# Graph convolution with residual layer norm: the node scales made as one 128-row product and turned on VectorE, x split further ahead, the bias as one stacked pass per block

## What was changed

The scales of a half are now made as one accumulation of two fp32r matmuls with 512 columns: the stationary operand holds W1's high and low part side by side, four times over (128 columns), the moving one is x's low and then high part. The result has W1's columns on partitions and the 512 nodes along a row. VectorE turns it by four 32-row transposes into node scales and adds the high and low parts. The same result, high in the upper 64 partitions and its rest in the lower 64, is kept (`nT`) as the moving operand of the bias: one fp32r matmul with b stacked eight times, placed at the start of an earlier unit of work of the block instead of in the last chunk. The reload of x for the bias, W1 transposed and W1 @ b go. The split of x moves nine tiles ahead of its use, with three buffers for the parts; the first two halves are split whole. Several small buffers move.

```diff
+    def x_step(tile):
+        return max(2 * tile - 16, tile - HT)
+    def bias_unit(h):
+        return next(u for u in range(h, UNITS, NB) if first[u] >= pos(8 * h - 4) + 4)
...
 # SyncE
-            def load_last(e):
...
-                sp.dma_start(x_last[:, e % XR], xT_d[e]).then_inc(xl_in[e % XR], 16)
-                while halves < HALVES and x >= burst_at(HT * halves - 10) + 3:
+                while halves < HALVES and x >= burst_at(HT * halves - 14) + 3:
...
 # GpSimd
+            lo_of_half(0)
+            lo_of_half(1)
-            for w in range(-5, TILES + 1):
+            for w in range(-1, TILES + 1):
...
-                if w + 5 < TILES:
-                    lo_of_x(w + 5)
+                if w + 9 < TILES:
+                    lo_of_x(w + 9)
...
 # ScalarE
-            def copy_node(h):
-                act.wait_ge(node_done, h + 1)
...
-                nc.scalar.copy(node[:, h % 2].rearrange("p t k -> p (t k)"), node_ps[h % 2]).then_inc(node_copied, 1)
+            def hi_of_node(h):
+                act.wait_ge(node_done, h + 1)
+                if h >= NR:
+                    act.wait_ge(b_used, bias_count(h - NR))
+                nc.scalar.copy(nT[:, h % NR], node_ps[:]).then_inc(nT_hi_done, 1)
...
-                    act.wait_ge(node_copied, h + 1)
+                    act.wait_ge(node_ready, h + 1)
...
 # VectorE
+            def node_scales(h):
+                dve.wait_ge(node_done, h + 1)
+                dve.wait_ge(nT_hi_done, h + 1)
...
+                turned_node = node_ps[:].rearrange("p (t i n) -> p i t n", t=HT, i=P // SQ)
+                for i in range(P // SQ):
+                    rows = slice(SQ * i, SQ * (i + 1))
+                    nc.vector.transpose(parts[rows].rearrange("p t s k -> p t (s k)"), turned_node[rows, i]
+                                        ).then_inc(node_turned, 1)
...
+                dve.wait_ge(node_turned, P // SQ * (h + 1))
+                nc.vector.tensor_tensor(node[:, h % 2], parts[:, :, 0], parts[:, :, 1], ALU.add
+                                        ).then_inc(node_ready, 1)
+            def lo_of_node(h):
+                dve.wait_ge(nT_hi_done, h + 1)
+                nc.vector.tensor_tensor(nT[P // 2:, h % NR], node_ps[P // 2:], nT[P // 2:, h % NR], ALU.subtract
+                                        ).then_inc(nT_lo_done, 1)
...
+                if x in scales_of:
+                    node_scales(scales_of[x])
+                if x - 2 in scales_of:
+                    lo_of_node(scales_of[x - 2])
...
 # TensorE
             def make_node(h):
-                pe.wait_ge(x_in[h % 2], 16 * (h // 2 + 1))
+                pe.wait_ge(xT_hi_done, HT * (h + 1))
+                pe.wait_ge(xT_lo_done, HT * (h + 1))
                 if h >= 1:
-                    pe.wait_ge(node_copied, h)
-                for t in range(HT):
-                    ins = nc.tensor.matmul(node_ps[h % 2][:, K * t:K * (t + 1)], xT[:, h % 2, P * t:P * (t + 1)],
-                                           w1_sb[:], start=True, stop=True)
-                ins.then_inc(node_done, 1)
+                    pe.wait_ge(nT_hi_done, h)
+                    pe.wait_ge(nT_lo_done, h)
+                    pe.wait_ge(node_turned, P // SQ * h)
+                w1 = w1_hl[:].rearrange("p i s k -> p (i s k)")
+                nc.tensor.matmul(node_ps[:], w1, xT_lo[:, h % XH], start=True, stop=False)
+                nc.tensor.matmul(node_ps[:], w1, xT_hi[:, h % XH], start=False, stop=True).then_inc(node_done, 1)
...
-                if j % 8 == 4 and 1 <= (j + 4) // 8 < HALVES:
-                    make_node((j + 4) // 8)
-                if j == 2 * TILES:
...
-                    nc.tensor.matmul(wb_ps, w1T_sb[:], b_sb[:], start=True, stop=True).then_inc(wb_done, 1)
+                if j % 8 == 3 and (j + 5) // 8 < HALVES:
+                    make_node((j + 5) // 8)
...
-            def bias_term(e):
...
-                pe.wait_ge(xl_in[e % XR], 16 * (e // XR + 1))
-                nc.tensor.matmul(acc[(LAST + e) % ACCS][:], wb[:], x_last[:, e % XR], start=False, stop=False
-                                 ).then_inc(b_used, 1)
+            def bias_term(u):
+                h = bias_at[u]
...
+                pe.wait_ge(nT_hi_done, h + 1)
+                pe.wait_ge(nT_lo_done, h + 1)
+                nc.tensor.matmul(acc[u % ACCS][:], b_hl[:], nT[:, h % NR], start=False, stop=False).then_inc(b_used, 1)
...
-                if u >= LAST and x == first[u] + 8:
-                    bias_term(u - LAST)
+                if x == first[u] + 2 and u in bias_at:
+                    bias_term(u)
```

More of the change, by code:

```diff
@@ L19 @@
 XR = 2
+XH = 3
+NR = 5
+SQ = 32
+SCRATCH = 1024
 LEAD = 22
@@ L23, with graph_norm_kernel @@
 EPS = 1e-05
-def graph_norm_kernel(nc, xT_d, xrow_d, adj_d, W1, W1T, W2, b, out):
+def graph_norm_kernel(nc, xT_d, xrow_d, adj_d, W1, W2, b, out):
     NB = xT_d.shape[0]
-    K = W1.shape[1]
-    F = W2.shape[1] // K
+    F = b.shape[1]
+    K = W2.shape[1] // F
     KB = 512 // F
@@ L51, in graph_norm_kernel @@
     STEPS = 2 * TILES + 4
-    assert F == P and KB == 4 and KA == 8 and KV == 8 and TILES * P == NB * ROWS
+    assert F == P and KB == 4 and KA == 8 and KV == 8 and TILES * P == NB * ROWS and 2 * K == SQ
     base = [sum(CHUNKS[:c]) for c in range(len(CHUNKS))]
@@ L90, in slot, with bias_count @@
         return (tile - base[2]) % TILES if tile >= base[2] else tile + CHUNKS[2]
+    def x_step(tile):
+        return max(2 * tile - 16, tile - HT)
+    x_split_at = {x_step(t): t for t in range(2 * HT, TILES)}
+    assert len(x_split_at) == TILES - 2 * HT
+    def bias_unit(h):
+        return next(u for u in range(h, UNITS, NB) if first[u] >= pos(8 * h - 4) + 4)
+    bias_at = {bias_unit(h): h for h in range(HALVES)}
+    bias_order = sorted(bias_at)
+    def bias_count(h):
+        return bias_order.index(bias_unit(h)) + 1
     with ExitStack() as ctx:
@@ L105, in graph_norm_kernel @@
             w2_lo = early.enter_context(nc.sbuf_tensor("w2_lo", [P, K, F], F32R))
-            xT = early.enter_context(nc.sbuf_tensor("xT", [P, 2, ROWS], F32))
         x_blk = sb("x_blk", [P, XR, QT * F])
-        x_last = sb("x_last", [P, XR, ROWS])
         fin = sb("fin", [P, 2, ROWS])
@@ L114, in graph_norm_kernel @@
         mix_raw = sb("mix_raw", [P, 2, F])
-        xT_hi = sb("xT_hi", [P, 2, ROWS], F32R)
-        xT_lo = sb("xT_lo", [P, 2, ROWS], F32R)
+        xT = sb("xT", [P, 2, ROWS])
+        xT_hi = sb("xT_hi", [P, XH, ROWS], F32R)
+        xT_lo = sb("xT_lo", [P, XH, ROWS], F32R)
         scaled = sb("scaled", [P, 2, KA, F])
@@ L121, in graph_norm_kernel @@
         node = sb("node", [P, 2, HT, K])
[L122 to L125, removed]
+        w1_sb = acc_sb[:, NB - 1, 0:P].rearrange("p (i s k) -> p i s k", s=2, k=K)
+        b_sb = acc_sb[:, NB - 1, P:P + F]
+        w1_hl = sb("w1_hl", [P, P // SQ, 2, K], F32R)
+        b_hl = sb("b_hl", [P, F], F32R)
+        nT = sb("nT", [P, NR, ROWS], F32R)
+        parts = sb("parts", [P, HT, 2, K])
         ident = sb("ident", [P, P])
@@ L137, in graph_norm_kernel @@
         prod = bank[2:6]
-        node_ps = [bank[7][:, HT * K * h:HT * K * (h + 1)] for h in range(2)]
-        wb_ps = bank[7][:, 2 * P:3 * P]
+        node_ps = bank[7]
         turned = [bank[2], bank[3]]
@@ L143, in graph_norm_kernel @@
         w1_in = sem("w1_in")
-        w1T_in = sem("w1T_in")
         b_in = sem("b_in")
@@ L148, in graph_norm_kernel @@
         ident_set = sem("ident_set")
+        w1_hi_done = sem("w1_hi_done")
+        w1_lo_done = sem("w1_lo_done")
+        b_hi_done = sem("b_hi_done")
+        b_lo_done = sem("b_lo_done")
         w2_hi_done = sem("w2_hi_done")
@@ L153, in graph_norm_kernel @@
         node_done = sem("node_done")
-        node_copied = sem("node_copied")
+        nT_hi_done = sem("nT_hi_done")
+        nT_lo_done = sem("nT_lo_done")
+        node_turned = sem("node_turned")
+        node_ready = sem("node_ready")
         prod_done = sem("prod_done")
@@ L166, in graph_norm_kernel @@
         drained = sem("drained")
-        wb_done = sem("wb_done")
-        wb_copied = sem("wb_copied")
         b_used = sem("b_used")
         xb_in = [sem(f"xb_in{s}") for s in range(XR)]
-        xl_in = [sem(f"xl_in{s}") for s in range(XR)]
         o_turned = sem("o_turned")
@@ L197, in load_x @@
                 if h >= 2:
-                    sp.wait_ge(node_done, h - 1)
                     sp.wait_ge(xT_hi_done, HT * (h - 1))
@@ L224, in load_rows @@
                 sp.dma_start(x_blk[:, e % XR], xrow_d[e]).then_inc(xb_in[e % XR], 16)
+            sp.dma_start(w1_sb, W1.rearrange("c (i s k) -> c i s k", s=2, k=K)).then_inc(w1_in, 16)
             load_x(0)
-            sp.dma_start(w1_sb[:], W1).then_inc(w1_in, 16)
             for q in range(4):
@@ L231, in _ @@
             load_x(1)
-            sp.dma_start(w1T_sb[:], W1T).then_inc(w1T_in, 16)
-            sp.dma_start(b_sb[:], b).then_inc(b_in, 16)
```

(110 more changed lines are left out.)

## What the kernel has to compute

```python
node = h @ W1                                  # h is x: 8192 x 16
hw = jnp.einsum('nc,kcf->nkf', h, W2)
x = jnp.einsum('nk,nkf->nf', node, hw)         # "mix", 8192 x 128
x = adj @ x
x = x + node @ b
return jax.nn.relu(x)
# around it: _layernorm(x + _L0_gnn_ref(x, adj, W1, W2, b), axis=-1)
```

## The kernel as it stood

| | before |
|---|---|
| median of 3 runs | 937.03 us (936.26 to 938.0) |
| profiled execution: time, span | 936.83 us, 934.8 us |
| TensorE (PE) busy | 918.0 us, 98% |
| TensorE weight loads (PEld) busy | 752.6 us, 81% |
| VectorE (DVE) busy | 835.7 us, 89% |
| ScalarE (ACT) busy | 724.9 us, 78% |
| GpSimd (POOL) busy | 306.4 us, 33% |
| DMA, mean over the span | 307 GB/s |
| chain of waits that ended last | PE 97%, DVE 1%, ACT 1%, DMA 1% |

### Profiler output for the unedited kernel

The page is one execution under the profiler, slowest core; times in us unless marked ns, Lnnn a source line. Parts: engine busy times, 40 slices in busy tenths (PEclk is TensorE's granted clock), DMA queues, the critical chain, the costliest instruction groups (busy, mean ns, idle before and its releaser), DMA issues.

```text
span 934.8 us, 12924 instructions
## 1 busy us (share of the span) xinstructions
PE 918.0 (98%) x4066; PEld 752.6 (81%) x4066; DVE 835.7 (89%) x1332; ACT 724.9 (78%) x1255; POOL 306.4 (33%) x263
## 2 busy tenths in 40 slices
PE   7899999999999999999999999999999999999996
PEld 5688888888888888888888888888788788788785
DVE  3989999998989898989898989999999999999995
ACT  6978787777778787777777777776877877887883
POOL 4745665554636435346344353221000000000000
PEclk9999999999999999999999999999999999999999
DMA  7267777778787877877777777776999999999990
GB/s 304 69 242 255 260 267 260 251 269 315 279 311 285 302 293 294 302 289 305 287 299 293 298 285 288 299 299 280 417 417 420 412 403 395 411 380 423 401 394 29
DMA packets 46931, 287.12 MB, mean 307 GB/s; under 512 B 5360, under 2 KB 5392, under 8 KB 14096
## 3 DMA queue, kind: packets, MB, share of 16 engines
q1 hardware_dynamic: 44560, 282.11, 78.3%
q10 hardware_dynamic: 2304, 4.20, 1.2%
HBM read 282.09 MB, written 4.19 MB: 306 GB/s over the span
## 4 chain that ended last, share of the span: by engine, by line
PE 97%; DVE 1%; ACT 1%; DMA 1%; issue 0%; SPq 0%; ACTq 0%
PE bank L602 25%; PE bank L604 25%; PE bank L607 25%; PE bank L569 6%; PE bank L570 6%; PE bank L571 6%; PE bank L617 1%; PE bank L545 1%; PE bank L628 1%; DMA scaled<-W 1%; DVE part L439 0%; ACT scaled L332 0%; ACT o_sb L375 0%; SPq L229 0%; DVE lo_ring L420 0%
## 5 line engine op out<-in xcount | busy, mean ns | idle before, releaser
L420 DVE TENSOR_TENSOR lo_ring<-a_ring,hi_ring 128x1024 fp32r<-128x1024 f32 x512 | 619.4, 1239 | 71.6 <-ACT hi_ring L359 68.9
L359 ACT CAST hi_ring<-a_ring 128x1024 fp32r<-128x1024 f32 x512 | 536.0, 1055 | 168.7 <-PE bank L607 155.6
L602 PE MATMUL bank<-hi_ring,mix_lo 128*128 128x512 f32 x1024 | 408.6, 399 | 0.0
L604 PE MATMUL bank<-hi_ring,mix_hi 128*128 128x512 f32 x1024 | 399.3, 390 | 0.0
L607 PE MATMUL bank<-lo_ring,mix_hi 128*128 128x512 f32 x1024 | 315.5, 389 | 0.0
L602 PEld LDWEIGHTS bank<-hi_ring,mix_lo 128*128 128x128 f32 x1024 | 192.6, 188 | 42.7 <-issue 3.4
L604 PEld LDWEIGHTS bank<-hi_ring,mix_hi 128*128 128x128 f32 x1024 | 192.6, 188 | 42.6 <-issue 3.8
L607 PEld LDWEIGHTS bank<-lo_ring,mix_hi 128*128 128x128 f32 x1024 | 192.3, 188 | 41.0
L272 POOL TENSOR_TENSOR scaled<-scaled 128x512 f32<-128x512 f32 x64 | 82.8, 1293 | 319.9 <-DVE lo_ring L420 310.6
L332 ACT ACTIVATE scaled<-bank,node 128x128 f32<-128x128 f32 x512 | 145.4, 367 | 5.0 <-PE bank L571 3.6
L282 POOL TENSOR_TENSOR mix_lo<-mix_raw,mix_hi 128x128 fp32r<-128x128 f32 x64 | 132.4, 2069 | 11.8 <-DVE lo_ring L420 7.6
(11 more groups left out here) (33 smaller groups left out, 239.7 us busy)
## 6 DMA issues: line engine op xcount, KB each, us to landing
a_ring<-adj SPq DMA_DIRECT2D x256, 1024.0 KB, 5.2
xT<-x_cols SPq DMA_DIRECT2D x16, 256.0 KB, 4.9
x_last<-x_cols SPq DMA_DIRECT2D x16, 256.0 KB, 8.1
x_blk<-x_rows SPq DMA_DIRECT2D x16, 256.0 KB, 5.3
out<-o_sb ACTq DMA_DIRECT2D x16, 256.0 KB, 7.4
scaled<-W SPq DMA_DIRECT2D x4, 256.0 KB, 4.3
w_sb<-W SPq DMA_DIRECT2D x1, 8.0 KB, 2.4
w1T_sb<-W1T SPq DMA_DIRECT2D x1, 8.0 KB, 4.7
```

The lines of the kernel that those rows point to most:

```text
L359: nc.scalar.copy(hi_ring[:, x % RING], a_ring[:, i % AR, 2 * (x % 2):2 * (x % 2) + 2]).then_inc(hi_done, 1)
L420: nc.vector.tensor_tensor(lo_ring[:, x % RING], a_ring[:, i % AR, 2 * (x % 2):2 * (x % 2) + 2], hi_ring[:, x % RING], ALU.subtract).then_i ...
L602: nc.tensor.matmul(sums, mix_lo[:, slot(t + n)], hi_ring[:, s, n], start=(x == first[u] and n == 0), stop=False)
L604: nc.tensor.matmul(sums, mix_hi[:, slot(t + n)], hi_ring[:, s, n], start=False, stop=False)
```

## Expected

The prediction took TensorE to bound the kernel, as long as VectorE keeps up. Minus 17 us of TensorE work plus 8 us given back made it 9 to 10 us faster: 927.5 us, within 918 to 937.

## Timing with the edit

Slower: a run takes 0.59% more time than it did.

The changed kernel took 941.45 us (median of 4 runs, 940.91 to 942.99) against 936.64 us: a ratio of 1.0059, with a 95% interval of 1.0046 to 1.0072. It is 0.6% slower, where 1% faster was forecast. The profiled execution took 942.99 us with a span of 941.3 us.

A forecast was written before the change was run, and what follows sets the result against it.

The forecast's parts named there:

- TensorE loses about 17 us of work: Whole kernel: sixteen biases fall from 13.6 to 3.7 us, a gain of 9.9; new scales gain 7 us.
- VectorE's new work costs about 2 us a half: Per half: subtraction about 0.6 us, add at most 0.30, four transposes 0.2 to 0.3 each; 32 us in all.
- 12.6 us net had been forecast for the bias that left it: Last chunk: sixteen biases at 0.85 us, 13.6 us before, leave it; 1 us is taken back for VectorE.
- 4 us are given back in the first chunk, as VectorE reaches its limit: First chunk: four halves add 8 us to VectorE in a stretch with 7% to spare; 4 us taken back.
- 1 us given back in the last chunk, as VectorE comes to 99%: Last chunk: a block falls by 0.85 us, taking VectorE from 94% to about 99%; 1 us back.
- 3 us more at the start and in the tiles ahead of the pairs: Before the pairs: 2 us for a longer start, 1 us more in the tiles that run before the pairs.
- the longer chain ahead of the first scales: Start: first scales now need the split of x, transposes and an add; 2 us longer.
- The way to the slower side: Stretches with tiles: transposes cost twice the estimate, VectorE binds at 4 us a half, some 25 us back, 945 us; slower 0.13.

## Looking back

### Why the prediction was wrong

The prediction was 927.5 us, some 9 us faster; the kernel took 941.45 us against 936.64, 0.6% slower. The main cause: while the pipeline fills, ahead of the first finished block of output columns (77.8 us, before it was 61.3), the new work stands on ScalarE and VectorE in front of work that TensorE waits for. The split of x now asks for a load that queues behind 5 MB of adjacency, and the transposes that turn the scales of a half (four tiles of 128 nodes) stand ahead of the sums that free TensorE's banks. With these loads issued first and the transposes and the add left out for 14 of the 16 halves (a variant for measuring only: those halves then use the scales of other nodes), the kernel took 924.51 us, so that the two together cost 16.9 us. By the profiles some 12 us lie ahead of the first block and some 6 in the first chunk, a little more than 16.9 together, as the profiled execution of the changed kernel was 1.5 us above its median. With the loads issued first and all work kept, only placed behind the sums, it took 931.76 us.

In the profiles the change adds up so: 16.5 us lost ahead of the first block and 5.9 in the first chunk, 15.9 gained by TensorE's lighter work, 6.5 us in all. The prediction had 3 and 4 us lost there, and 17 less 1 gained.

- **TensorE loses about 17 us of work: right.** The second and third chunk together fell by 2.9 us, the last by 12.4, and the first by 0.6 us once the turning was left out, 15.9 us in all. In the last chunk 12.6 us net had been forecast for the bias that left it, from 0.85 us per full fp32 matmul, and 12.4 came.
- **VectorE's new work costs about 2 us a half: right, a little low.** It measured 2.3 us: four transposes of 1.34 us together, an add of 0.3 and a subtraction of 0.7. The Trainium skill, "VectorE: DVE Perf Modes", section "The three transpose paths", has VectorE turn only blocks of 32 x 32 independently of each other; this kernel's strips are cut in such blocks, and one of 32 x 128 took 311 ns.
- **4 us are given back in the first chunk, as VectorE reaches its limit: the size a little low, the cause not shown.** With the transposes and the add left out the chunk took 125.6 us, so that 131.5 us means 5.9 given back. TensorE's 4.3 us of idle time there are nearly all waits for VectorE (3.4 us for sums, 0.7 for the bias's subtraction). Compared with before, VectorE is busy for 7.4 us more, its gaps shrink by only 2.1, and the chunk is 5.3 us longer. With the turning moved behind the sums it took 131.6 us, so that this place gains nothing; but VectorE is still idle for 8.4 us of the chunk (10.4 with the turning moved), so it is not simply full. How much of this is the order within each group of four pairs was not tried.
- **1 us given back in the last chunk, as VectorE comes to 99%: the size right, the way not.** It is 13.6 less 12.4, 1.2 us. But VectorE is at 95% and TensorE has 0.2 us of gaps there. What the trace shows instead is that TensorE's weight loads for turning a finished block wait 15 times for VectorE's last sum of the block, 5.6 us in all, against twice and 1.4 us before. That the size came out was in part luck.
- **3 us more at the start and in the tiles ahead of the pairs: this step failed.** The first block was finished 16.5 us later, at 77.8 us. The prediction priced the longer chain ahead of the first scales at 2 us, which was right by itself (the first scaling starts at 11.83 us, not 9.41), and spread the turning over VectorE's spare time. It didn't ask what stands behind the new work on each engine, and for what that work waits: VectorE stood for 10.3 us at the second half's transposes, and the sums of the first tile, whose bank was ready at 18.4 us, started at 25.59; with the turning placed behind them they started at 19.71. With x's loads issued first, 7.4 of the 16.5 us go; with the turning behind the sums, 7.0; with both, 10.2; with x first and no turning, 12.3. Of the remaining 4.2 us, 2.4 are there by the start of the first scaling. The rest fits a wait that this last variant keeps: the second half is still turned ahead of the sums of the first tile (transposes at 20.23 us, sums at 22.35), and TensorE waits 2.6 us, until 23.62.
- **The way to the slower side was named with another mechanism.** It had VectorE bind in every stretch with tiles at 4 us a half, waits included. The work stayed at 2.3 us; with the 12.6 us that VectorE was idle ahead of transposes it is some 3 us, but 10.3 of these fell on the second half alone. The second and third chunk got faster, and the larger part of the loss was a matter of order in the first tenth of the run.

Part of the price of such waits is the clock. Behind the wait of 3.45 us at 62 us the granted clock was 0.50 (1.2 GHz) until 71.7 us, 0.43 us a matmul, and then the full one (2.4 GHz), 0.23 us. That added 2.6 us to the wait. Past its first 17 us the kernel before paid this once: behind its wait of 3.0 us it ran at 0.43 us a matmul from 43 to 49.9 us. The changed kernel has three such stretches ahead of its first block, from 27, 45 and 66 us, each behind one of its waits. With the turning left out, one still follows a wait of 2.71 us.

### What to carry to other kernels

A sum of engine times tells what a change can give in the steady part; what it took was settled here mostly where the pipeline fills, by the order of the instructions on each engine. For each new instruction ask what it waits for at that moment and what stands behind it: here the transposes of a later half held up the sums of the first tile for 7 us, at a price of 1.3 us of work. When a consumer moves ahead, its load must move ahead in the queue as well: the load of x had taken 15 us before the change too, and nobody had waited for it.

### What the runs showed that was not expected

A wait of 3.45 us cost TensorE 6 us: the wait, and 2.6 us more at half clock behind it. The kernel before has a wait of 3.0 us with the like behind it. And a load of 256 KB, quick by itself (2.6 us at best), took 15 us behind five of 1 MB, in both kernels; only the changed one shows it as a wait. With two such loads issued ahead of the five, none took more than 6.7 us.
